# A graph attention kernel in which both runs of values stand at the step's end, and V1 ahead of the second scores

## The chip, the cores and the metric

One core of one Trainium2 chip runs the whole program. Its engines are TensorE (PE), VectorE (DVE), ScalarE (ACT), GpSimd (POOL) and SyncE (SP), which here only issues transfers. Each engine runs its own list of instructions strictly in order; between engines there are semaphores. The time is device microseconds, the median of several runs; the kernel before takes 716.02 us (715.79 to 716.83 in three runs).

## The reference

128 graphs `b`, each with 128 nodes of 256 features, go through two layers with a residual.

```
h = relu(layernorm(x))
x = x + relu(max over features of (adj @ h) + bias)       # layer 0: one number per node and graph
h = relu(layernorm(x))
q, k, v = h @ w_qkv, in 8 heads of 32
p = softmax(q k^T * scale, only where adj is not 0)
o = (p v) @ w_proj + b_proj
x = x + o + layernorm(o) * gamma + beta
```

Layer 0's `A` and `C` are the same product, since both weights are `adj`, so that only the maximum over features and the bias are left. Adding one number to a node's features leaves its layernorm as it was, and so both layers start from the same `h`.

## The kernel before

**Steps.** Four graphs (`G`) form a step; there are 32. The work is a pipeline: in step `t` the scores of step `t` are formed, the values of `t-1`, and the output projection of `t-2`; `x` of `t+2` and `t+3` is normalised and loaded. Most factors are split into a high and a low half of 16 bits, and a product is three matmuls.

**What sets the order.** For each engine a string `ORDER` lists the pieces of a step, with `FIRST` and `LAST` for the first step and for what comes after the last one (a `+` there means a step later). Each piece is a letter and a number, and a function `step` maps it to code. Within a piece `wait_ge` holds the engine until a semaphore has reached a count. Nothing else moves work.

**PE's pieces.** Q0 to Q3 (`project_qk`, line 413) form q and k of two quarters, alternately into `a_ps[0]` and `a_ps[1]`. K0, K1 (`mask_scores`, line 434) lay the mask into the four score banks `sc_ps`, S0, S1 (line 456) add the scores; from those come the row maxima. N1, E0, E1 (lines 434, 485, 495) form the same scores transposed, with the maxima subtracted, for the exponentials. P0 to P3 and Y0 to Y3 (`values`, lines 522 and 525) are the eight units of the values: p times v, and the sums of p, for four heads of one graph in each unit. R0, R1 (`spread`, line 542) lay out the reciprocals of the sums, O0 to O3 (`project_o`, line 557) project the output, L0, L1 (line 395) are layer 0, V0, V1 (line 425) form v, M0 (line 466) transposes the maxima.

**What PE waits for.** K0 waits until the first four exponentials of the step before have been taken out of the banks, since it overwrites them:

```python
                if e:
                    pe.wait_ge(p_ready, UNITS * (t - 1) + HC * (j + 1))
```

N1 waits likewise for the maxima of the first four banks (`smax_ready`), O0 for the first half of the scaled values in high and low parts (`ohi_ready` from ACT, `olo_ready` from POOL), Q2 and S0 for both parts of q and k.

**ACT's pieces.** R0 to R3 (line 618) normalise and rectify the `h` of the next step, H0 to H3 (line 626) form its high half, Q0 to Q3 (`qk_high`, line 650) take q and k out of `a_ps`, E0 to E7 (line 669) are the exponentials, C0, C1 (`o_high`, line 682) the high half of the scaled values, B (line 701) puts the bias, O (line 688) takes the projected output, V0, V1 (line 643) take v, N0 to N3 (line 661) lay the second mask, M0 (line 656) takes the maxima. A0 and Y0 (`take_pv`, line 675) take the two halves of the values out of PSUM.

**DVE's pieces.** I0 to I2 (lines 855, 858, 860, 864) invert the sums, Q0 to Q3 (line 824) form the low half of q and k behind ACT's high half, O0, O1 (line 873) scale the values, S0 to S7 (line 836) are the row maxima, L0, L1 (line 817) the maxima of layer 0, X and B are statistics, U0 and M0 finish the row maxima. F0 to F3 (`finish`) end a step of output: F0 and F2 form two tiles `t_sb` each (line 895), F1 and F3 two tiles `y_sb` (line 901).

**POOL and SP.** POOL forms the low halves of `h` (H, line 1101) and of the scaled values (C, `o_low`, line 1107), small numbers (X, N, W, K), and issues the stores (D, line 1159), which add `y_sb` to the output. For those SP copies `x` into the output beforehand (`copy_x`, line 293), loads `x` (line 306) and transposes `h` (line 322).

Of the kernel before, what the change touches and what calls it, by code (L numbers as in the profile page):

```python
# [54 lines left out]
def build(nc, x, adj, bias0, w_qkv, w_proj, b_proj, gamma, beta, out):  # L55
# [3 lines left out]
    with ExitStack() as ctx:  # L59
# [539 lines left out]
        def _(act):  # L599
# [128 lines left out]
            ORDER = ("R0 Q0 R1 H0 R2 Y0 E0 E1 E2 Q1 E3 C0 B0 Q2 H1 R3 O0 H2 H3 B1 C1 Q3 O1 B2 E4 O2 E5 B3 E6 "  # L728
                  "E7 L0 O3 V0 G0 G1 N0 N1 N2 N3 M0 A0 V1").split()
            FIRST = ("R0 R1 H0 Q0 Q1 H1 R2 R3 H2 H3 Q2 Q3 Z0 Z1 V0 V1 N0 N1 N2 N3 M0 L0").split()  # L730
            LAST = ("E0 E1 E2 E3 Y0 B0 E4 E5 E6 E7 C0 C1 A0 B1 B2 B3 G2 G3 Y0+ O0 B0+ O1 B1+ O2 B2+ C0+ O3 "
                  "C1+ B3+ G4 G5 G6 G7 O0+ O1+ O2+ O3+ J0+ J1+ W0+ W1+").split()
# [60 lines left out]
        def _(dve):  # L793
# [165 lines left out]
            LAST = ("I0 I1 I2 H3 O0 O1 I0+ I1+ I2+ B0 O0+ O1+ B1 B2 B3 A0 A1 W0 W1 B0+ B1+ A0+ W2 B2+ B3+ A1+ "  # L959
                  "W3 W2+ W3+ P0 Y0 Y1 Y2 Y3 V0+ V1+ Z0+ Z1+ Y2+ Y3+").split()  # L960
# [283 lines left out]
```

## Time and profile before

| | |
|---|---|
| median of 3 runs | 716.02 us |
| the profiled execution | 715.45 us |
| its span on the core | 713.7 us |
| mean granted clock of PE | 0.995 |
| PE busy | 688.5 us (96%), 16123 matmuls |
| DVE, ACT, POOL busy | 612.6, 586.8, 430.3 us |
| share of PE in the chain that ended last | 93% |

The profiled execution is one run of the program with every instruction recorded. Its span is the time from its first to its last instruction; what lies between span and time is outside the core's program. Busy is a share of time, not of work: PE's matmuls overlap, and their ends are modelled. In a timeline a row is one group of equal instructions in order, with its start, the time from its first start to its last end, and, in brackets, how long the engine had been idle and what released it.

### The profile page before, as it was taken

The page shows a single profiled execution, that of the slowest core. Times are in us where ns is not written, and L with a number is a line of the kernel's source. Part 1 is how long each engine was busy: PE and PEld are TensorE (multiplying, and loading weights), DVE is VectorE, ACT ScalarE, POOL GpSimd, SP SyncE. Part 2 cuts the span into 40 slices and gives each one's busy share as a digit, 9 for nine tenths or more (in the row PEclk, how much of TensorE's full clock was granted, in tenths as well). Part 3 has the DMA queues.
Part 4 walks back from the last instruction along what each step waited for, and adds up shares of the span by engine and source line. Part 5 has one row for each costly group of instructions (what it writes and reads, how often), then busy time and mean ns, then how long its engine had stood idle before and what let it go on. Part 6 is the DMA issues. An engine that isn't in the chain of part 4 may idle for free.

```text
span 713.7 us, 37757 instructions
## 1 busy us (share of the span) xinstructions
PE 688.5 (96%) x16123; PEld 525.1 (74%) x16123; DVE 612.6 (86%) x1495; ACT 586.8 (82%) x1298; POOL 430.3 (60%) x743
## 2 busy tenths in 40 slices
...
GB/s 192 102 91 91 92 119 93 93 109 104 99 113 103 81 115 98 109 103 113 86 106 102 111 92 120 90 94 108 105 99 114 100 85 115 96 77 77 33 34 60
DMA packets 107735, 70.01 MB, mean 98 GB/s; under 512 B 71856, under 2 KB 105392, under 8 KB 105648
## 3 DMA queue, kind: packets, MB, share of 16 engines
...
q8 instruction: 128, 2.10, 1.2%
...
## 4 chain that ended last, share of the span: by engine, by line
PE 93%; DVE 3%; ACT 2%; issue 1%; DMA 1%; SPq 0%; DVEq 0%
PE a_ps L413 22%; PE a_ps L425 12%; PE sum_ps L557 12%; PE pv_ps L522 9%; PE sum_ps L525 8%; PE sc_ps L456 7%; PE sc_ps L485 7%; PE a_ps L395 6%; PE sc_ps L434 5%; PE pv_ps L542 2%; PE sc_ps L495 2%; ACT p_sb L669 1%; DVE smax L836 1%; DMA adj_sb<-in_adj 1%; PE sum_ps L466 0%
## 5 line engine op out<-in xcount | busy, mean ns | idle before, releaser
L669 ACT ACTIVATE p_sb<-sc_ps 128x512 f32<-128x512 f32 x252 | 140.7, 603 | 24.4 <-PE sc_ps L495 20.6
L836 DVE TENSOR_REDUCE smax<-sc_ps 128x4 f32<-128x512 f32 x256 | 158.3, 680 | 1.9 <-PE sc_ps L456 1.8
L413 PE MATMUL a_ps<-hT,w_hi 128*128 128x512 f16 (+1 forms) x752 | 140.4, 309 | 1.1 <-DVE qk_lo L824 1.1
L1107 POOL TENSOR_TENSOR oT_lo<-oT,oT_hi 128x256 f16<-128x256 f32 x128 | 84.8, 675 | 83.5 <-ACT oT_hi L682 83.5
L824 DVE TENSOR_TENSOR qk_lo<-a_ps,qk_hi 128x512 f16<-128x512 f32 x128 | 86.2, 674 | 20.3 <-ACT qk_hi L650 19.2
L522 PE MATMUL pv_ps<-p_sb,v_sb 128*32 128x128 f32 x2000 | 102.4, 276 | 0.0
L525 PE MATMUL sum_ps<-p_sb,sel_sum 128*32 128x128 f32 x2016 | 101.9, 273 | 0.0
L661 ACT ACTIVATE sc_ps<-mask_n 128x512 f32<-128x512 bf16 x128 | 76.3, 601 | 31.0 <-DVE smax L836 31.0
L1159 POOL DMA_DIRECT2D out<-y_sb x60 | 73.0, 1217 | 42.7 <-DMA out<-in_x 25.3
L1101 POOL TENSOR_TENSOR h_parts<-h_sb,h_parts 128x256 f16<-128x256 f32 x126 | 82.2, 675 | 18.7 <-ACT h_parts L626 14.0
L413 PEld LDWEIGHTS a_ps<-hT,w_hi 128*128 128x128 f16 x752 | 69.5, 98 | 25.3 <-ACT qk_hi L650 1.5
L413 PE MATMUL a_ps<-hT,w_lo 128*128 128x512 f16 (+1 forms) x376 | 85.4, 309 | 0.0
L650 ACT ACTIVATE qk_hi<-a_ps 128x512 f16<-128x512 f32 x128 | 77.8, 608 | 2.8 <-PE a_ps L413 2.8
L618 ACT ACTIVATE h_sb<-x_sb,shift,rstd 128x256 f32<-128x256 f32 x124 | 76.1, 616 | 3.6 <-POOL shift L1094 3.6
L425 PE MATMUL a_ps<-w_hi,hT 128*128 128x256 f16 x512 | 77.1, 273 | 0.0
L688 ACT ACTIVATE o_sb<-sum_ps 128x256 f32<-128x256 f32 x120 | 46.1, 384 | 35.6 <-PE sum_ps L557 31.2
L879 DVE BATCH_NORM_STATS2 st<-o_sb 128x6 f32<-128x256 f32 x124 | 49.1, 417 | 26.3 <-ACT o_sb L688 26.3
L1131 POOL TENSOR_SCALAR w_sb<-gamma_sb,rstd 128x256 f32<-128x256 f32 x120 | 67.9, 584 | 3.1
L522 PEld LDWEIGHTS pv_ps<-p_sb,v_sb 128*32 128x32 f32 x2000 | 55.4, 109 | 9.7 <-issue 6.3
L873 DVE TENSOR_TENSOR oT<-pv_ps,pv_sb 128x512 f32<-128x512 f32 x62 | 42.9, 691 | 22.2 <-PE pv_ps L542 22.2
L525 PEld LDWEIGHTS sum_ps<-p_sb,sel_sum 128*32 128x32 f32 x2016 | 60.9, 110 | 0.0
L425 PEld LDWEIGHTS a_ps<-w_hi,hT 128*128 128x128 f16 x512 | 47.5, 98 | 18.0 <-issue 6.1
...
## 6 DMA issues: line engine op xcount, KB each, us to landing
...
hT<-h_parts SPq DMA_TRANSPOSE x33, 5.9
...
```

The source lines that it names most:

```text
L413: mm = nc.tensor.matmul(a_ps[c % 2][:].rearrange("p (b n) -> p b n", b=G)[:, half], w[:, dc, col:col + P], hT[:, par, part, half, dc], sta ...
L425: mm = nc.tensor.matmul(a_ps[i][:, bb * D:(bb + 1) * D], hT[:, par, part, 2 * i + bb, dc], w[:, dc, 2 * D:3 * D], start=(k == 0), stop=(k ...
L522: nc.tensor.matmul(values_ps(g, u // PAIR)[HD * i:HD * (i + 1), u % PAIR], v_sb[:, par, b, HD * h:HD * (h + 1)], p_half(g, j)[:, i, b], st ...
L525: mm = nc.tensor.matmul(sum_ps[HD * i:HD * (i + 1), 0], sel_sum[:, u], p_half(g, j)[:, i, b], start=False, stop=True, skip_group_check=True)
L557: mm = nc.tensor.matmul(o_ps(g, b), o[:, b, j], w[:, j], start=False, stop=True, skip_group_check=True)
L650: nc.scalar.activation(qk_hi[:, t % 2, c // 2, c % 2].rearrange("p b n -> p (b n)"), a_ps[c % 2][:], ACT.Copy).then_inc(qkhi_ready, 1)
L661: nc.scalar.activation(sc_ps[i][:], mask_n[:, 1].unsqueeze(1).to_broadcast([P, HC, N]), ACT.Copy).then_inc(laid_first, 1)
L669: nc.scalar.activation(p_half(g, j)[:, i], sc_ps[i][:], ACT.Exp, scale=SCALE).then_inc(p_ready, 1)
L824: nc.vector.tensor_tensor(qk_lo[:, t % 2, c // 2, c % 2].rearrange("p b n -> p (b n)"), a_ps[c % 2][:], qk_hi[:, t % 2, c // 2, c % 2].rea ...
L836: nc.vector.tensor_reduce(smax[:, i, 0, j], sc_ps[i][:], AX.X, ALU.max).then_inc(smax_ready, 1)
L1101: nc.gpsimd.tensor_tensor(h_parts[:, par, 1, b], h_sb[:, b], h_parts[:, par, 0, b], ALU.subtract).then_inc(hlo_ready, 1)
L1107: nc.gpsimd.tensor_tensor(oT_lo[:, b], oT[:, b], oT_hi[:, b], ALU.subtract).then_inc(olo_ready, 1)
```

## The change

The change touches all five engines; no instruction of the steady state is added or taken away.

- **PE.** Y0 to Y3 move from behind Q0 of the next step to behind P3 of the same one, so that the eight units of values stand in one run at the step's end. V1 moves from behind P3 to ahead of K1. For this Y writes `a_ps[1]` in place of `pv_ps`: it waits for ACT's copy of V1, and Q1 of the next step waits for ACT's copy of Y.
- **ACT.** `take_pv` of the second half (Y0) moves with it, from ahead of E0 to the end of the step before; V1 goes ahead of the masks N, A0 between them.
- **DVE.** I0 to I2 stand ahead of Q0. Three of the four finishes move a step later: F1 behind Q0, F2 behind Q1, F3 behind Q3.
- **POOL.** The stores follow their finishes: D0 at the step's start, D1 behind C3.
- **SP.** `copy_x` goes to the step's start and issues in two pairs, behind a product of E0 and behind S0.
- The lists for the first and for the last steps are adapted, and one wait (`clo_ready`) goes from PE to DVE.

```diff
         def values_ps(g, i):
-            return a_ps[1][:].rearrange("p (u n) -> p u n", n=N) if g == STEPS - 1 and i == 0 else pv_ps[:]
+            return a_ps[1][:].rearrange("p (u n) -> p u n", n=N) if (g == STEPS - 1) == (i == 0) else pv_ps[:]
...
                 wait(sp, copied, 16 * G * t)
                 for b in range(G):
-                    sp.wait_ge(smax_ready, UNITS * t + HC + b + 1)
+                    if b == 0:
+                        wait(sp, st_psum, DC * (t - 1) + 1 if t else 0)
+                    elif b == 2:
+                        sp.wait_ge(s_psum, DC * t + 1)
                     nc.sync.dma_start(out[G * t + b], x[G * t + b]).then_inc(copied, 16)
...
                 if c < 2:
                     wait(pe, v_ready, 2 * t - 1 + c)
+                    if c == 1:
+                        wait(pe, pv_ready, 2 * (t - 1))
...
-                elif u % PAIR == 0:
-                    pe.wait_ge(v_ready, 2 * g + b // 2 + 1)
-                    wait(pe, pv_ready, 2 * g + b // 2)
-                if u == PAIR:
-                    pe.wait_ge(clo_ready, min(g + 2, STEPS))
+                elif u == 0:
+                    pe.wait_ge(v_ready, 2 * g + 1)
+                    wait(pe, pv_ready, 2 * g)
+                elif u == PAIR:
+                    pe.wait_ge(v_ready, 2 * (g + 2))
...
-                elif kind == "Y" and d:
-                    values(t - 2, (k + 1) % SLOTS, PAIR + i)
+                elif kind == "Y" and e:
+                    values(t - 1, (k + 2) % SLOTS, PAIR + i)
...
-                elif kind == "Y" and d:
-                    take_pv(t - 2, 1)
+                elif kind == "Y" and e:
+                    take_pv(t - 1, 1)
...
-            ORDER = ("I0 Q0 I1 I2 O0 Q1 O1 Q2 S0 S1 S2 S3 Q3 B0 L0 X0 X1 L1 B1 B2 B3 G0 S4 S5 S6 S7 U0 F0 M0 "
-                  "F1 F2 F3").split()
+            ORDER = ("I0 I1 I2 Q0 F1 O0 Q1 F2 O1 Q2 S0 S1 S2 S3 Q3 F3 B0 L0 X0 X1 L1 B1 B2 B3 G0 S4 S5 S6 S7 "
+                  "U0 F0 M0").split()
...
-                elif kind == "F" and d and not (t == STEPS - 1 and i == 3):
+                elif kind == "F" and d and i == 0:
                     finish(t - 2, i)
-                elif kind == "H":
-                    finish(STEPS - 3, i)
+                elif kind == "F" and t >= 3 and i:
+                    finish(t - 3, i)
...
-                elif kind == "D" and d:
-                    store(t - 2, i)
+                elif kind == "D" and t >= 3:
+                    store(t - 3, i)
```

PE around the end of a step, before. L525 is the last product of P3, then come V1 (L425), M0 (L466), Q0 of the next step (L413) and the first unit of Y:

```order
L525 MATMUL sum_ps<-p_sb,sel_sum 32x128 x4
L425 MATMUL a_ps<-w_hi,hT 128x256 x4
L425 MATMUL a_ps<-w_lo,hT 128x256 x2
L425 MATMUL a_ps<-w_hi,hT 128x256 x4
L425 MATMUL a_ps<-w_lo,hT 128x256 x2
L466 MATMUL sum_ps<-identf,smax 128x128
L413 MATMUL a_ps<-hT,w_hi 128x256 x4
L413 MATMUL a_ps<-hT,w_lo 128x256 x2
L413 MATMUL a_ps<-hT,w_hi 128x256 x4
L413 MATMUL a_ps<-hT,w_lo 128x256 x2
L522 MATMUL pv_ps<-p_sb,v_sb 32x128 x4
```

The same place now (line numbers are those of the changed kernel: L528 and L531 are the values, L471 is M0, L418 Q0, L490 the first product of E0):

```order
L531 MATMUL sum_ps<-p_sb,sel_sum 32x128 x4
L528 MATMUL a_ps<-p_sb,v_sb 32x128 x4
L531 MATMUL sum_ps<-p_sb,sel_sum 32x128 x4
L471 MATMUL sum_ps<-identf,smax 128x128
L418 MATMUL a_ps<-hT,w_hi 128x256 x4
L418 MATMUL a_ps<-hT,w_lo 128x256 x2
L418 MATMUL a_ps<-hT,w_hi 128x256 x4
L418 MATMUL a_ps<-hT,w_lo 128x256 x2
L490 MATMUL sc_ps<-qk_hi 128x128 x4
```

Between Q0 and E0 there is nothing now, and between the values and M0 no V1.

ACT from the end of a step to the exponential E3, before. `pv_sb` is `take_pv`, `v_sb` the copy of V1, `h_sb` and `h_parts` are R and H, `qk_hi` the copies of Q0 and Q1, `p_sb` the exponentials:

```order
L675 ACTIVATE pv_sb<-pv_ps 128x512
L643 ACTIVATE v_sb<-a_ps1 128x512
L618 ACTIVATE h_sb<-x_sb,shift1,rstd1 128x256
L650 ACTIVATE qk_hi<-a_ps0 128x512
L618 ACTIVATE h_sb<-x_sb,shift1,rstd1 128x256
L626 ACTIVATE h_parts<-h_sb 128x256
L618 ACTIVATE h_sb<-x_sb,shift1,rstd1 128x256
L675 ACTIVATE pv_sb<-pv_ps 128x512
L669 ACTIVATE p_sb<-sc_ps0 128x512
L669 ACTIVATE p_sb<-sc_ps1 128x512
L669 ACTIVATE p_sb<-sc_ps2 128x512
L650 ACTIVATE qk_hi<-a_ps1 128x512
```

The same place now, from behind the copy M0 of the maxima:

```order
L680 ACTIVATE pv_sb<-a_ps1 128x512
L623 ACTIVATE h_sb<-x_sb,shift1,rstd1 128x256
L655 ACTIVATE qk_hi<-a_ps0 128x512
L623 ACTIVATE h_sb<-x_sb,shift1,rstd1 128x256
L631 ACTIVATE h_parts<-h_sb 128x256
L623 ACTIVATE h_sb<-x_sb,shift1,rstd1 128x256
L674 ACTIVATE p_sb<-sc_ps0 128x512
L674 ACTIVATE p_sb<-sc_ps1 128x512
L674 ACTIVATE p_sb<-sc_ps2 128x512
L655 ACTIVATE qk_hi<-a_ps1 128x512
L674 ACTIVATE p_sb<-sc_ps3 128x512
```

The second `take_pv` stands ahead of the first rectify; between the copy of Q0 and the exponentials there are R1, H0 and R2, as before.

DVE from the reciprocal of the sums to the first row maximum of a step, before:

```order
L855 RECIPROCAL rsum<-sum_ps 128x128
L824 TENSOR_TENSOR qk_lo<-a_ps0,qk_hi 128x512
L858 CAST rsum16<-rsum 128x128
L860 MEMSET sum_ps 128x256
L864 SCALAR_TENSOR_TENSOR rpair<-rsum16,lo_rows,rsum 128x128
L873 TENSOR_TENSOR oT<-pv_ps,pv_sb 128x512
L824 TENSOR_TENSOR qk_lo<-a_ps1,qk_hi 128x512
L873 TENSOR_TENSOR oT<-pv_ps,pv_sb 128x512
L824 TENSOR_TENSOR qk_lo<-a_ps0,qk_hi 128x512
L836 TENSOR_REDUCE smax<-sc_ps0 128x4
```

The same place now; `y_sb` is F1 and `t_sb` F2, both of the step before:

```order
L861 RECIPROCAL rsum<-sum_ps 128x128
L864 CAST rsum16<-rsum 128x128
L866 MEMSET sum_ps 128x256
L870 SCALAR_TENSOR_TENSOR rpair<-rsum16,lo_rows,rsum 128x128
L829 TENSOR_TENSOR qk_lo<-a_ps0,qk_hi 128x512
L907 SCALAR_TENSOR_TENSOR y_sb<-t_sb,base2,beta_sb 128x256 x2
L879 TENSOR_TENSOR oT<-pv_ps,pv_sb 128x512
L829 TENSOR_TENSOR qk_lo<-a_ps1,qk_hi 128x512
L901 SCALAR_TENSOR_TENSOR t_sb<-o_sb,mv2,w2_sb 128x256 x2
L879 TENSOR_TENSOR oT<-pv_ps,pv_sb 128x512
L829 TENSOR_TENSOR qk_lo<-a_ps0,qk_hi 128x512
L841 TENSOR_REDUCE smax<-sc_ps0 128x4
```

Four instructions of the finishes now stand ahead of the row maxima; before, they stood ahead of the reciprocal.

## Rows read from the trace of the kernel before

**Rows 1.** The page, shares of the engines: busy us (share of the span) xinstructions.

```profile
PE 688.5 (96%) x16123; PEld 525.1 (74%) x16123; DVE 612.6 (86%) x1495; ACT 586.8 (82%) x1298; POOL 430.3 (60%) x743
```

**Rows 2.** Busy time by windows, one step of the steady state.

```profile
core 0: us, PE busy (x) PEld busy (x) DVE busy (x) ACT busy (x) POOL busy (x), PEclk, DMA share, GB/s
344.85:366.04 21.19, 21.19 (x504) 16.25 (x502) 18.83 (x47) 18.01 (x40) 13.29 (x24) 1.00 0.54 102
```

**Rows 3.** Timeline, that step, PE: start, length, line, tiles, count.

```profile
344.85 0.60 PE L413 MATMUL a_ps<-hT,w_hi 128*128 128x256 f16 x4
...
345.94 0.38 PE L413 MATMUL a_ps<-hT,w_lo 128*128 128x256 f16 x2
346.26 0.42 PE L522 MATMUL pv_ps<-p_sb,v_sb 128*32 128x128 f32 x8
346.50 0.40 PE L525 MATMUL sum_ps<-p_sb,sel_sum 128*32 128x128 f32 x8
...
347.81 0.40 PE L525 MATMUL sum_ps<-p_sb,sel_sum 128*32 128x128 f32 x8
348.14 0.23 PE L485 MATMUL sc_ps<-qk_hi 32*128 32x128 f16 x4
...
352.32 0.43 PE L434 MATMUL sc_ps<-mask_q,identb 32*32 32x512 bf16 x16
...
353.47 0.39 PE L557 MATMUL sum_ps<-wp_hi,oT_hi 128*128 128x256 f16 x2
...
356.84 0.43 PE L434 MATMUL sc_ps<-mask_k,identb 32*32 32x512 bf16 x16
...
366.04 0.38 PE L413 MATMUL a_ps<-hT,w_hi 128*128 128x256 f16 x2
```

**Rows 4.** Timeline, that step, ACT: the copy of Q0, E3, the first `o_high`.

```profile
346.77 0.61 ACT L650 ACTIVATE qk_hi<-a_ps 128x512 f16<-128x512 f32 x1
...
351.19 0.63 ACT L669 ACTIVATE p_sb<-sc_ps 128x512 f32<-128x512 f32 x1
351.67 0.66 ACT L682 ACTIVATE oT_hi<-oT 128x512 f16<-128x512 f32 x1
```

**Rows 5.** Timeline, step 1, ACT and PE: copies of Q0 and Q1, E3, K0.

```profile
32.02 0.58 ACT L650 ACTIVATE qk_hi<-a_ps 128x512 f16<-128x512 f32 x1
...
35.22 0.61 ACT L650 ACTIVATE qk_hi<-a_ps 128x512 f16<-128x512 f32 x1
35.69 0.62 ACT L669 ACTIVATE p_sb<-sc_ps 128x512 f32<-128x512 f32 x1
...
36.36 0.44 PE L434 MATMUL sc_ps<-mask_q,identb 32*32 32x512 bf16 x16 [1.37 <-ACT p_sb L669]
```

**Rows 6.** Timeline, the step of rows 3, POOL: the first `o_low`.

```profile
352.42 0.67 POOL L1107 TENSOR_TENSOR oT_lo<-oT,oT_hi 128x256 f16<-128x256 f32 x1 [2.56 <-ACT oT_hi L682]
```

**Rows 7.** Timeline, DVE: O0, Q1, four row maxima; a pair of finishes.

```profile
350.91 0.69 DVE L873 TENSOR_TENSOR oT<-pv_ps,pv_sb 128x512 f32<-128x512 f32 x1 [0.49 <-PE pv_ps L542]
351.52 0.68 DVE L824 TENSOR_TENSOR qk_lo<-a_ps,qk_hi 128x512 f16<-128x512 f32 x1
...
353.77 2.47 DVE L836 TENSOR_REDUCE smax<-sc_ps 128x4 f32<-128x512 f32 x4
...
367.64 0.88 DVE L895 SCALAR_TENSOR_TENSOR t_sb<-o_sb,mv,w_sb 128x256 f32<-128x256 f32 x2
```

**Rows 8.** Timelines, DVE and POOL at the same time: a step's end, the tail.

```profile
365.21 0.49 POOL L1131 TENSOR_SCALAR w_sb<-gamma_sb,rstd 128x256 f32<-128x256 f32 x1
365.64 0.48 DVE L895 SCALAR_TENSOR_TENSOR t_sb<-o_sb,mv,w_sb 128x256 f32<-128x256 f32 x1
365.67 0.72 POOL L1131 TENSOR_SCALAR w_sb<-gamma_sb,rstd 128x256 f32<-128x256 f32 x1
...
705.40 0.94 POOL L1145 TENSOR_TENSOR x_sb<-x_sb,v_sb 128x256 f32<-128x256 f32 x1
705.67 0.95 DVE L920 SCALAR_TENSOR_TENSOR h_sb<-v_sb,mv_last,gamma_sb 128x256 f32<-128x256 f32 x1
```

More of the change, by code:

```diff
@@ L323, in transpose_h @@
                                             h_parts[:, par].rearrange("p a b d -> p (a b d)")).then_inc(hT_in, 16)
-            ORDER = ("X0 T0 C0").split()
+            ORDER = ("C0 X0 T0").split()
             FIRST = ("T0 X0 C0").split()
@@ L558, in project_o @@
                 mm.then_inc(o_psum, 1)
-            ORDER = ("Q0 Y0 Y1 Y2 Y3 E0 Q1 R0 Q2 R1 K0 S0 O0 Q3 L0 O1 N1 E1 O2 L1 V0 O3 K1 S1 P0 P1 P2 P3 V1 "
+            ORDER = ("Q0 E0 Q1 R0 Q2 R1 K0 S0 O0 Q3 L0 O1 N1 E1 O2 L1 V0 O3 V1 K1 S1 P0 P1 P2 P3 Y0 Y1 Y2 Y3 "
                   "M0").split()
             FIRST = ("Q2 K0 S0 Q3 L0 L1 K1 S1 V0 V1 M0").split()
-            LAST = ("E0 Y0 Y1 Y2 Y3 N1 E1 R0 P0 P2 R1 P1 P3 Y0+ Y1+ Y2+ Y3+ O0 O1 O2 R0+ R1+ O3 O0+ O1+ O2+ "
-                  "O3+").split()
+            LAST = ("E0 R0 R1 N1 E1 P0 P2 Y0 Y2 O0 P1 P3 Y1 Y3 O1 O2 R0+ R1+ O3 O0+ O1+ O2+ O3+").split()
             def step(t, kind, i, k, a, e, d, prep, norm, load):
@@ L671, in take_pv @@
             def take_pv(g, i):
-                act.wait_ge(pv_psum, UNITS * g + PAIR * (i + 1))
+                act.wait_ge(pv_psum, UNITS * g + PAIR * (i + 1) + (2 if g == STEPS - 1 and i == 0 else 0))
                 if i == 0:
@@ L724, in widen_last @@
                                      scale=rstd_last[:, G + b:G + b + 1]).then_inc(wide_last, 1)
[L728 to L732, printed above, removed]
+            ORDER = ("R0 Q0 R1 H0 R2 E0 E1 E2 Q1 E3 C0 B0 Q2 H1 R3 O0 H2 H3 B1 C1 Q3 O1 B2 E4 O2 E5 B3 E6 E7 "
+                  "L0 O3 V0 G0 G1 V1 N0 N1 N2 A0 N3 M0 Y0").split()
+            FIRST = ("R0 R1 H0 Q0 Q1 H1 R2 R3 H2 H3 Q2 Q3 Z0 Z1 L0 V0 N0 V1 N1 N2 N3 M0").split()
+            LAST = ("E0 E1 E2 E3 B0 C0 C1 E4 E5 E6 E7 B1 B2 B3 O0 B0+ A0 G2 G3 Y0 O1 B1+ O2 B2+ C0+ O3 C1+ "
+                  "B3+ G4 G5 G6 G7 O0+ O1+ O2+ O3+ J0+ J1+ W0+ W1+").split()
             def step(t, kind, i, k, a, e, d, prep, norm, load):
@@ L854, in invert_sums @@
                     dve.wait_ge(pv_psum, UNITS * (g + 1))
+                    dve.wait_ge(clo_ready, min(g + 2, STEPS))
                     nc.vector.reciprocal(rsum[:], sum_ps[:, 0, :]).then_inc(rsum_ready, 1)
@@ L952, in finish_last @@
                                                x_sb[:, g % SLOTS, b], ALU.mult, ALU.add).then_inc(y_ready, 1)
[L956 to L957 removed]
+            ORDER = ("I0 I1 I2 Q0 F1 O0 Q1 F2 O1 Q2 S0 S1 S2 S3 Q3 F3 B0 L0 X0 X1 L1 B1 B2 B3 G0 S4 S5 S6 S7 "
+                  "U0 F0 M0").split()
             FIRST = ("Q0 Q1 X0 X1 Q2 Z0 S0 S1 S2 Q3 S3 L0 L1 S4 S5 S6 S7 U0 M0 Z1").split()
[L959 to L960 removed]
+            LAST = ("I0 I1 I2 O0 F1 O1 F2 F3 I0+ I1+ I2+ B0 O0+ O1+ B1 B2 B3 A0 A1 W0 W1 B0+ B1+ A0+ W2 B2+ "
+                  "B3+ A1+ W3 W2+ W3+ P0 Y0 Y1 Y2 Y3 V0+ V1+ Z0+ Z1+ Y2+ Y3+").split()
             def step(t, kind, i, k, a, e, d, prep, norm, load):
```

5 lines of the change are left out of this document (3 added, 2 removed).

## The prediction

> **What bounds the kernel now.** I read the shares of the engines first. TensorE (PE) is busy for 96% of the span [rows 1]; then one step of the steady state by windows: its 21.19 us hold 21.19 us of PE, against 18.83 of VectorE (DVE), 18.01 of ScalarE (ACT) and 13.29 of GpSimd (POOL), and the granted clock is 1.00, the upper level of 2.4 GHz, throughout [rows 2]. So in the middle of the run nothing makes PE wait; a step takes what PE's instructions take one behind the other. The other three engines matter only where they hand something to PE, and the question is how much margin each handover has. For that I read the timeline of that step on PE [rows 3], ACT [rows 4], POOL [rows 6] and DVE [rows 7], with times counted from the first matmul of Q0 (344.85).
>
> **What PE gains.** Before, the four units of Y stood alone between Q0 and E0: from 346.26 to E0 at 348.14 is 1.88 us [rows 3]. Now they follow P directly. Inside a run a unit costs (347.81 - 346.50) / 3 = 0.437 us [rows 3], four 1.75. The difference, 0.13 us, is two of the small gaps that PE leaves when it changes the shape of its tiles. V1 moves between O3 and K1, both neighbours it fits to, and Y3 takes V1's place ahead of M0: no change. An undisturbed step would be 21.19 - 0.13 = 21.06 us.
>
> **What PE loses: cover.** Those 1.88 us of Y also stood between Q0 and everything that PE does later in the step. All of PE's starts after E0 now come 1.88 us sooner after Q0: K0 at 352.32 - 344.85 - 1.88 = 5.59, O0 at 353.47, that is 6.74, N1 at 356.84, that is 10.11 [rows 3]. What they wait for does not come 1.88 us sooner, since it hangs on Q0's own result.
>
> *The chain on ACT to K0.* Q0's last pair starts at 345.94 and takes 0.38 [rows 3], so it ends at 1.47; ACT's copy of it (line 650) can start at about 1.51. Before it started at 346.77, that is 1.92 [rows 4], only because ACT was behind. The new order takes one piece of some 0.48 from ahead of it, 1.44, so it is PE that now releases it. From there ACT has the same instructions as in step 1 of the kernel before, where there was no Y and no `take_pv` either: copy 32.02, E3 at 35.69, and PE's K0 at 36.36, behind an idle stretch of 1.37 that ACT's line 669 ended [rows 5]. That is 36.36 - 32.02 = 4.34 from the copy to K0. K0 can come at 1.51 + 4.34 = 5.85, not 5.59: PE waits 0.26. Moving `take_pv` out of this chain was worth its 0.48; taking Y from PE cost 1.88.
>
> *On to O0.* O0 needs POOL's first `o_low`, which needs ACT's first `o_high`, behind E3. From E3 at 351.19 to POOL's end at 352.42 + 0.67 is 1.90 [rows 4, 6]; E3 is 35.69 - 32.02 = 3.67 behind the copy [rows 5]. So 1.51 + 3.67 + 1.90 = 7.08, with 0.06 to PE 7.14, against 6.74: the wait since Q0 is 0.40 in all. These waits don't add; the largest counts.
>
> *On to N1, by DVE.* N1 needs the row maxima of the first four score tiles. ACT's copy of Q1 is 35.22 - 32.02 = 3.20 behind Q0's and takes 0.61 [rows 5]: DVE can start on it at 5.35. Then DVE has the low half of Q1 (0.61, the distance 350.91 to 351.52), the second finish, new here (two instructions of 0.40 each, of a pair that takes 0.88), O1 and Q2 (0.61 each), the four maxima (2.47) [rows 7], and 0.06 to PE: 5.35 + 5.16 = 10.51 against 10.11. Again 0.40.
>
> *Two engines at one port.* The second finish and POOL's `o_low` now fall together: its second instruction starts at 5.35 + 0.61 + 0.40 = 6.36, `o_low` at 1.51 + 3.67 + (352.42 - 351.19) = 6.41. The trace shows what such a pair costs. A POOL instruction that started at 365.67, 0.03 behind a finish of DVE, took 0.72 where its neighbour took 0.49, and the finish kept its 0.48; one of DVE that started at 705.67, while POOL's 705.40 ran, took 0.95 and ended 0.28 after POOL's end [rows 8]. So the first to start keeps its time, the other waits. DVE leads by 0.05: I let POOL pay, 0.72 - 0.49 = 0.23, and O0 comes 0.40 + 0.23 = 0.63 late. The Trainium skill, SBUF — State Buffer, section "Who interferes with whom", says that a DVE instruction with two inputs in SBUF and a GpSimd instruction that reads SBUF exclude each other, and the one that issues first holds the port for its whole length. The trace agrees, with the 0.72 and the 0.95 above. By that rule POOL pays here, as in my sum; were it DVE's to pay, the first rival's time would follow.
>
> **Edits that I cost at nothing.** The first finish (0.88, a pair as in [rows 7]) lies behind Q0's low half and ahead of O0, whose input comes from R0 behind E0 and Q1: covered, and if not, it is 0.1 or 0.2 on the way to N1. The third, behind Q3, delays the maxima of layer 0 and with them V1, which now stands ahead of K1; I count it as just covered by the 0.63 of delay that V1 has as well, and if that fails it costs up to its half, 0.4 a step. Y in `a_ps[1]` waits for ACT's copy of V1, with P's 1.75 us and K1 and S1 between; Q1 waits for ACT's copy of Y, which stands ahead of ACT's copy of Q0 (1.51), while Q1 comes behind all of E0. On POOL the first store now stands ahead of `o_low`; it follows the first finish, some 4 us after Q0, and has until 6.41; late, it delays O0 by as much. On SP the copies of x now stand ahead of the loads of x and the transpose, but the later pair waits for S0, and the loads wait for the maxima behind S0 anyway.
>
> **Start and end.** The Y of the last full step moves forward into the loop: step 1 gains four units, 1.75, and the tail loses them. In step 1 the shorter way on ACT from M0 to K0 and the earlier `lay_first` give back part of the 1.37 of [rows 5]: I take +0.9 (from +0.4 to +1.75). In the tail the spreads R0 and R1 now come without cover: I take -1.2 (from -1.75 to 0).
>
> **The sum.** 28 steps (3 to 30) at -0.13 + 0.63 = +0.50: 14.0. Step 2 has no finish, so 0.40 - 0.13 = +0.3; step 31 has no rectify ahead of E0 on ACT, so about 0. With +0.9 and -1.2 it is +14.0. The profiled execution took 715.45, 1.75 more than its span, and lies 0.57 below the median of 716.02 that is compared: 716.0 + 14.0 = 730 us.
>
> **Rivals.**
> - *POOL wins the port* (its chain could be 0.05 shorter than I think). Then DVE's second instruction ends 0.28 behind `o_low`, at 7.36 and not 6.84, and N1 comes 0.40 + 0.52 = 0.92 late. 28 x 0.79 = 22.1, and the ends: 738. For it: the lead of 0.05 is no more than my rounding. Against: the order that the rows give.
> - *The port costs nothing.* The two just miss each other; 0.40 late, 29 x 0.27 - 0.3: 723.5. For it: pieces that only touch.
> - *Only K0 waits*, if DVE and POOL keep pace: 0.26 late, 29 x 0.13: 719.5.
> - *The cover holds, and it is faster.* If ACT gets from Q0 to K0 in 4.08 (5.59 - 1.51) and DVE as well, only the 0.13 is left: 30 x 0.13 = 3.9, with the ends 712. It decides at 0.13 of wait per step. Against it stands step 1, which shows 4.34 for the very same row of instructions.
> - *No difference*: a wait of exactly about 0.13 a step, or the change in PE's order gains more than I read.
> - *V1 waits as well*, 0.4 on top: 740 to 745.
>
> **Chances.** Forecast 0.40; POOL wins 0.22; no price at the port 0.15; only K0 0.07; cover holds 0.07; no difference 0.03; V1 too or more 0.06. The likeliest is 730. The range reaches from 718, below the case of K0 alone, to 739, above that of POOL: about 0.84 of the chances with their spread of some 2 us each. About 0.2% is what can be told from no change here. Faster has 0.07, within 0.2% 0.03, slower 0.90.
>
> **What would show it.** In the profile after: PE busy below 96%, and in its waits K0 (the mask lines) released by ACT's exponentials, O0 by POOL's `oT_lo`, N1 by DVE's `smax`, about 29 times each where they wait; a step of 21.7 us; E0 straight behind Q0 with a gap as ahead of Y before; ACT's copy of Q0 idle ahead of it, released by PE; POOL's first `o_low` near 0.9 us, or the second instruction of the second finish near 1.0 if POOL wins. If a step is 21.06 us and PE never waits, the argument on cover is wrong; if the step is 21.3 to 21.5, that on the port is.

## The result, and the profile of the changed kernel

The changed kernel takes 746.3 us (median of four runs, 745.6 to 746.6) against 716.05 before: 1.042 times as long, with a 95% interval from 1.0407 to 1.0433. It is slower, as forecast, but by 30 us and not by 14. The profiled execution of it has a span of 744.8 us against 713.7, 31.1 more; the working below is made on that difference.

Shares of the engines on the page, to be read against [rows 1]:

```profile
PE 696.6 (94%) x16123; PEld 529.5 (71%) x16123; DVE 621.6 (83%) x1495; ACT 586.9 (79%) x1298; POOL 419.2 (56%) x743
```

One step by windows, with the columns of [rows 2]; it begins at Q0 (358.42) and ends at the next one:

```profile
358.41:380.52 22.11, 21.38 (x503) 16.36 (x502) 18.96 (x46) 18.01 (x40) 12.91 (x23) 1.00 0.54 98
```

The step is 22.11 us long instead of 21.19, at the same granted clock of 1.00, and PE is no longer busy all through it: it waits. Where, the timeline of PE shows (start, length, line, tiles, count):

```profile
358.42 0.60 PE L418 MATMUL a_ps<-hT,w_hi 128*128 128x256 f16 x4
...
363.66 0.39 PE L548 MATMUL pv_ps<-rpair,sel_row 128*128 128x128 f16 x4
364.29 0.44 PE L439 MATMUL sc_ps<-mask_q,identb 32*32 32x512 bf16 x16 [0.24 <-ACT p_sb L674]
...
365.29 0.22 PE L461 MATMUL sc_ps<-qk_lo,qk_hi 32*128 32x128 f16 x4
365.89 0.38 PE L563 MATMUL sum_ps<-wp_hi,oT_hi 128*128 128x256 f16 x2 [0.38 <-issue]
...
373.68 0.38 PE L563 MATMUL sum_ps<-wp_hi,oT_lo 128*128 128x256 f16 x2
374.16 0.61 PE L430 MATMUL a_ps<-w_hi,hT 128*128 128x256 f16 x4
```

K0 (L439) starts 5.87 us after Q0, O0 (L563) 7.47, and V1 (L430) follows O3's last group by 0.48. Without waits K0 would stand at 5.59 and O0 at 6.74, by [rows 3] and the working of the prediction. Counted by the distance from start to start, and against the same places where nothing waits, the three waits are 0.31 at K0 (PE is ready for it 0.03 sooner than the 5.59), 0.45 more at O0 and 0.27 more at V1: 1.03 us a step. What released them stands in the timelines of ACT, POOL and DVE of the same step:

```profile
359.93 0.60 ACT L655 ACTIVATE qk_hi<-a_ps 128x512 f16<-128x512 f32 x1
...
363.62 0.62 ACT L674 ACTIVATE p_sb<-sc_ps 128x512 f32<-128x512 f32 x1
364.10 0.66 ACT L687 ACTIVATE oT_hi<-oT 128x512 f16<-128x512 f32 x1
...
364.85 0.95 POOL L1113 TENSOR_TENSOR oT_lo<-oT,oT_hi 128x256 f16<-128x256 f32 x1 [0.55 <-ACT oT_hi L687]
...
368.90 1.30 POOL L1113 TENSOR_TENSOR oT_lo<-oT,oT_hi 128x256 f16<-128x256 f32 x2
...
364.39 0.87 DVE L901 SCALAR_TENSOR_TENSOR t_sb<-o_sb,mv,w_sb 128x256 f32<-128x256 f32 x2
...
369.08 0.69 DVE L829 TENSOR_TENSOR qk_lo<-a_ps,qk_hi 128x512 f16<-128x512 f32 x1 [0.23 <-ACT qk_hi L655]
369.69 1.19 DVE L907 SCALAR_TENSOR_TENSOR y_sb<-t_sb,base,beta_sb 128x256 f32<-128x256 f32 x2
...
373.45 0.66 DVE L822 TENSOR_REDUCE amax<-a_ps 128x2 f32<-128x512 f32 x1
```

ACT's copy of Q0 starts 1.51 after Q0 instead of 1.92 [rows 4], and 3.69 later comes E3 (3.67 in [rows 5]). POOL's first `o_low` takes 0.95 instead of the 0.67 of [rows 6], while DVE's second finish keeps its 0.87: POOL pays at the port, as forecast, and does so in each of the 28 steps (0.94 or 0.95). The third finish, on the other hand, takes 1.19, since its first half meets POOL's last `o_low`. V1 needs the second maximum of layer 0 (`amax`), which stands behind that finish on DVE: it ends at 374.11, and V1 starts at 374.16.

Two places outside the steady state are new. In step 31 DVE's second finish takes 3.50 us instead of 0.87, and PE loses 2.3 us behind it (it waits 1.36 for the low half of Q2 and 0.83 for row maxima):

```profile
695.10 3.50 DVE L901 SCALAR_TENSOR_TENSOR t_sb<-o_sb,mv,w_sb 128x256 f32<-128x256 f32 x2
...
694.40 1.22 POOL L1165 DMA_DIRECT2D out<-y_sb  x1 [5.67 <-DVE y_sb L907]
695.43 1.53 POOL L1113 TENSOR_TENSOR oT_lo<-oT,oT_hi 128x256 f16<-128x256 f32 x2
696.70 1.60 POOL L1143 TENSOR_TENSOR x_sb<-x_sb,beta_sb 128x256 f32<-128x256 f32 x2
```

POOL runs four instructions one right behind the other, a row in what follows, until 698.30, and only 0.30 behind them does DVE's come to its end. And in the tail PE runs at the lower of its two clock levels. Windows from the last M0 on:

```profile
713.08:716.02 2.94, 1.51 (x69) 1.04 (x66) 2.08 (x6) 2.25 (x6) 0.67 (x2) 1.00 0.03 6
716.02:723.40 7.38, 6.59 (x152) 5.29 (x152) 6.91 (x8) 5.30 (x12) 3.80 (x5) 0.54 0.26 38
723.40:733.70 10.30, 8.31 (x128) 6.45 (x120) 7.10 (x18) 8.19 (x22) 6.85 (x9) 1.00 0.20 28
```

PE stood still for half of the first stretch, since R0 has lost its cover; in the second the granted clock is 0.54 on average (2.4 GHz is 1.00, 1.2 GHz is 0.50). In that stretch, too, DVE's second finish is held:

```profile
718.45 4.12 DVE L901 SCALAR_TENSOR_TENSOR t_sb<-o_sb,mv,w_sb 128x256 f32<-128x256 f32 x2
...
718.49 1.22 POOL L1165 DMA_DIRECT2D out<-y_sb  x1 [4.74 <-DVE y_sb L907]
719.30 2.98 POOL L1113 TENSOR_TENSOR oT_lo<-oT,oT_hi 128x256 f16<-128x256 f32 x4
```

The second of its two instructions starts at 718.85 and takes 3.73, to 0.29 behind the end of POOL's row.

Where the 31.1 us went, from M0 to M0: start and step 1 +1.2, step 2 +0.35, steps 3 to 29 27 x 0.915 = +24.7, step 30 +0.6, step 31 +2.3, the tail, from the last M0 to DVE's last instruction, +2.0 (29.2 us instead of 27.2).

### The profile page after: what moved, and what is told of

Its sections match the earlier page's. It is cut to its first block, busy times and chain, and to the rows that moved or that the text cites. A ratio compares the mean times of both kernels' runs of the same rounds, so it can differ in the third digit from the quotient of the medians.

```text
span 744.8 us, 37793 instructions
## 1 busy us (share of the span) xinstructions
PE 696.6 (94%) x16123; PEld 529.5 (71%) x16123; DVE 621.6 (83%) x1495; ACT 586.9 (79%) x1298; POOL 419.2 (56%) x743
## 4 chain that ended last, share of the span: by engine, by line
PE 41%; ACT 26%; DVE 20%; issue 11%; DMA 0%; POOL 0%; DVEq 0%; SPq 0%; ACTq 0%; POOLq 0%
PE sum_ps L531 7%; ACT p_sb L674 7%; PE a_ps L430 7%; PE sc_ps L461 6%; ACT h_sb L623 6%; DVE st L810 5%; DVE amax L822 4%; PE pv_ps L528 4%; DVE y_sb L907 4%; PE sum_ps L563 4%; PE a_ps L528 4%; PE sc_ps L439 3%; ACT h_parts L631 3%; ACT qk_hi L655 2%; ACT pv_sb L680 2%
## 5 line engine op out<-in xcount | busy, mean ns | idle before, releaser
L674 ACT ACTIVATE p_sb<-sc_ps 128x512 f32<-128x512 f32 x252 | 139.9, 599 | 21.9 <-PE sc_ps L500 21.9
L418 PE MATMUL a_ps<-hT,w_hi 128*128 128x512 f16 (+1 forms) x752 | 140.4, 309 | 1.1 <-DVE qk_lo L829 1.1
L1113 POOL TENSOR_TENSOR oT_lo<-oT,oT_hi 128x256 f16<-128x256 f32 x128 | 92.5, 745 | 29.0 <-ACT oT_hi L687 29.0
L531 PE MATMUL sum_ps<-p_sb,sel_sum 128*32 128x128 f32 x2016 | 101.5, 273 | 0.0
L418 PEld LDWEIGHTS a_ps<-hT,w_hi 128*128 128x128 f16 x752 | 71.2, 100 | 25.4 <-ACT qk_hi L655 1.5
L418 PE MATMUL a_ps<-hT,w_lo 128*128 128x512 f16 (+1 forms) x376 | 85.4, 309 | 0.0
L430 PE MATMUL a_ps<-w_hi,hT 128*128 128x256 f16 x512 | 77.1, 273 | 2.8
L623 ACT ACTIVATE h_sb<-x_sb,shift,rstd 128x256 f32<-128x256 f32 x124 | 74.5, 603 | 3.6 <-POOL shift L1100 3.6
L693 ACT ACTIVATE o_sb<-sum_ps 128x256 f32<-128x256 f32 x120 | 45.6, 380 | 29.1 <-PE sum_ps L563 21.9
L430 PEld LDWEIGHTS a_ps<-w_hi,hT 128*128 128x128 f16 x512 | 47.0, 98 | 23.2 <-DVE amax L822 17.9
L907 DVE SCALAR_TENSOR_TENSOR y_sb<-t_sb,base,beta_sb 128x256 f32<-128x256 f32 x120 | 61.2, 550 | 0.0
L531 PEld LDWEIGHTS sum_ps<-p_sb,sel_sum 128*32 128x32 f32 x2016 | 60.6, 110 | 0.0
L901 DVE SCALAR_TENSOR_TENSOR t_sb<-o_sb,mv,w_sb 128x256 f32<-128x256 f32 x120 | 58.4, 528 | 0.0
L1137 POOL TENSOR_SCALAR w_sb<-gamma_sb,rstd 128x256 f32<-128x256 f32 x120 | 56.4, 488 | 3.1
L563 PE MATMUL sum_ps<-wp_hi,oT_hi 128*128 128x256 f16 x240 | 46.0, 273 | 10.9 <-issue 10.8
L528 PE MATMUL pv_ps<-p_sb,v_sb 128*32 128x128 f32 x1008 | 51.5, 276 | 0.0
```

The lines of the kernel that those rows point to most:

```text
L418: mm = nc.tensor.matmul(a_ps[c % 2][:].rearrange("p (b n) -> p b n", b=G)[:, half], w[:, dc, col:col + P], hT[:, par, part, half, dc], sta ...
L430: mm = nc.tensor.matmul(a_ps[i][:, bb * D:(bb + 1) * D], hT[:, par, part, 2 * i + bb, dc], w[:, dc, 2 * D:3 * D], start=(k == 0), stop=(k ...
L528: nc.tensor.matmul(values_ps(g, u // PAIR)[HD * i:HD * (i + 1), u % PAIR], v_sb[:, par, b, HD * h:HD * (h + 1)], p_half(g, j)[:, i, b], st ...
L531: mm = nc.tensor.matmul(sum_ps[HD * i:HD * (i + 1), 0], sel_sum[:, u], p_half(g, j)[:, i, b], start=False, stop=True, skip_group_check=True)
L623: nc.scalar.activation(h_sb[:, b], x_sb[:, par, b], ACT.Relu, bias=shift1[:, par, b:b + 1], scale=rstd1[:, par, b:b + 1]).then_inc(h_ready, 1)
L674: nc.scalar.activation(p_half(g, j)[:, i], sc_ps[i][:], ACT.Exp, scale=SCALE).then_inc(p_ready, 1)
```

## The experiments

All comparisons are with the kernel before on the same chip, whose median was 715.3 to 717.0 in the five groups of runs. The letters are those of the orders; a step is the distance from M0 to M0.

**1. The second finish early** (f2_early).

```diff
-            ORDER = ("I0 I1 I2 Q0 F1 O0 Q1 F2 O1 Q2 ...
+            ORDER = ("I0 I1 I2 Q0 F1 O0 F2 Q1 O1 Q2 ...
```

> The changed kernel (746.3 us, step 22.11) with DVE's second finish ahead of Q1 instead of behind it; nothing else moves. Theory A (the loss is cover and the port of DVE and POOL): the finish then ends about 5.7 us after Q0, before POOL's first o_low starts at 6.4, so that o_low takes 0.67 again and not 0.95; PE's O0 starts 0.27 earlier, K0's wait (0.31 a step) and V1's stay: 28 x 0.27 = 7.6, and DVE is no longer held for 3 us in step 31 and PE loses no 2.3 there: 746.3 - 9.9 = 736. Theory B (the loss sits in V1's new place or in the bank that Y and V1 share): no difference, 746. Theory C (DVE is simply too busy with the added pieces): N1 waits instead, 746 or above.

Measured: 737.05 us, ratio 1.0273 [1.0255, 1.0291], a step of 21.82; step 31, too, takes only 21.52. POOL's first `o_low` is back to its time:

```profile
362.23 0.67 POOL L1113 TENSOR_TENSOR oT_lo<-oT,oT_hi 128x256 f16<-128x256 f32 x1 [0.54 <-ACT oT_hi L687]
```

The meeting at the port costs 0.29 a step, and 2.0 of the 2.3 of step 31 (23.50 in the changed kernel).

**2. The third finish late** (f3_late).

```diff
-  Q3 F3 B0 L0 X0 X1 L1 B1     (DVE)        C2 C3 D1 B2 ... B7 X0 N0     (POOL)
+  Q3 B0 L0 X0 X1 L1 F3 B1     (DVE)        C2 C3 B2 ... B7 X0 D1 N0     (POOL)
```

> The changed kernel with DVE's third finish behind the second maximum of layer 0 instead of ahead of the first, and POOL's second store behind the reciprocal root of x instead of ahead of it. Theory A: V1 waits 0.27 a step for that maximum, of which the finish with its stall at the port is 0.79; the wait goes, and K0 and O0 keep theirs: a step of 21.84, 28 x 0.27 = 7.6, 738.7 us. If the maximum is not what V1 waits for (theory B, a bank still held by its reader): 746. Theory C: the third finish now meets POOL's power function, 1 us long, and delays the last statistics and with them the widening that the next first finish needs: slower, 748 to 750.

Measured: 741.5 us, 1.0338 [1.0321, 1.0356]. The wait at V1 is gone (V1 follows O3's last group by 0.22), and the steps of the second half take 21.82, as expected:

```profile
374.06 0.38 PE L563 MATMUL sum_ps<-wp_hi,oT_lo 128*128 128x256 f16 x2
374.28 0.60 PE L430 MATMUL a_ps<-w_hi,hT 128*128 128x256 f16 x4
```

Nine early steps took 21.9 to 22.9, because PE's Q0 stopped in its middle for up to 1.2 us there; that ate 3.7 of the 7.6 us. What Q0 waited for, the trace does not name.

**3. V1 behind S1** (v1_later).

```diff
-  L1 V0 O3 V1 K1 S1 P0
+  L1 V0 O3 K1 S1 V1 P0
```

> The changed kernel with v's second half behind S1 instead of ahead of K1 on PE. Theory A: the maximum of layer 0 is long there, the wait of 0.27 a step goes; but V1 now stands between shapes that it does not share, one more change of shape of about 0.1: a net gain of 0.17 a step, 28 x 0.17 = 4.8, 741.5 us. Theory B (V1's early place costs nothing): 28 x 0.1 = 2.8 slower, 749. Theory C: Y writes the bank that V1 left and now waits for ACT's copy of it, since only P stands between: 0.3 and more a step, 750 or above.

Measured: 741.6 us, 1.0338 [1.0322, 1.0353], a step of 21.93: 0.18 less, as worked out. V1's wait was real, and Y does not wait for `a_ps[1]` even with V1 directly ahead of P.

**4. ACT's chain shortened** (act_f2), with the second finish early.

```diff
-  R0 Q0 R1 H0 R2 E0 E1 E2 Q1 E3 C0 B0 Q2 H1 R3       (ACT)      D0 C0 H0 H1 C1      (POOL)
+  R0 Q0 R1 E0 E1 E2 Q1 E3 C0 B0 Q2 H0 R2 H1 R3       (ACT)      D0 C0 C1 H0 H1      (POOL)
```

> The changed kernel with the second finish ahead of Q1 on DVE, and on ACT one h_high and one rectify taken from between the copy of Q0 and the exponentials to behind the copy of Q2 (on POOL the second o_low then stands ahead of the first two h_low). Theory A (the chain on ACT from Q0's copy to the fourth exponential sets K0, and with POOL's o_low O0): the fourth exponential ends about 5.1 us after Q0 and not 5.8, K0 (5.59) and O0 (6.74) no longer wait, 0.31 + 0.45 a step; but V1 then comes 0.76 sooner, while DVE's maximum of layer 0 comes only some 0.4 sooner, so V1 waits 0.6: a step of about 21.7, 746.3 - 28 x 0.41 - 2.3 = 732.5. If waits simply added up (each removed by itself), a step of 21.4: 724. Theory B (the chain is set by DVE or by PE's own order): no better than the kernel with the second finish moved alone.

Measured: 730.25 us, 1.0183 [1.0168, 1.0198], a step of 21.67. The size is as expected, the way to it is not. K0 and O0 no longer wait. But S0 now does, as it needs the low half of Q1, which DVE forms behind the second finish:

```profile
357.48 0.43 PE L439 MATMUL sc_ps<-mask_q,identb 32*32 32x512 bf16 x16
358.30 0.24 PE L461 MATMUL sc_ps<-qk_hi 32*128 32x128 f16 x4 [0.38 <-ACT qk_hi L655]
```

K0 to S0 is 0.82 instead of 0.37, which is 0.45 of new wait, and V1 keeps 0.14. (The releaser that the view names, ACT's copy, had long been done.) Waits do not add up: one removed uncovers another.

**5. PE kept busy in the tail** (tail_fill). Eleven products of `w_hi` and `hT` into a free bank.

```diff
+                for n in range(count):
+                    nc.tensor.matmul(a_ps[1][:].rearrange("p (b n) -> p b n", b=G), w_hi[:, 0, 0:P],
+                                     hT[:, 0, 0, :, 0], start=True, stop=True)
...
-            LAST = ("E0 R0 R1 N1
+            LAST = ("E0 B0 R0 B1 R1 N1
```

> The changed kernel with eleven matmuls more behind the last step, whose result nobody reads: seven ahead of the spread R0 and four ahead of R1, where PE stands still for 1.64 and 1.01 us. Theory A (the clock falls because PE stood still there, and the stretch of 7.4 us that follows ran at 0.50 to 0.61 for that): the granted clock stays at 1.00 there, and the tail, 29.2 us, is some 2.5 shorter (up to 3.5, as the exponentials and DVE's scaling between the groups do not shorten): 743.8 us. Theory B (the tail is set by DVE, whose t_sb took 3.73 us at the port): the clock may rise, the time does not: 746.3.

Measured: 746.7 us, 1.0432 [1.0413, 1.0452]: no difference. Windows of the tail:

```profile
716.60:723.70 7.10, 7.10 (x222) 5.56 (x224) 6.66 (x8) 5.57 (x14) 3.81 (x5) 1.00 0.32 39
723.70:727.60 3.90, 1.80 (x28) 1.21 (x18) 3.64 (x4) 3.51 (x9) 3.08 (x4) 1.00 0.40 45
727.60:733.60 6.00, 4.00 (x23) 2.80 (x24) 4.83 (x14) 3.17 (x8) 2.68 (x5) 0.54 0.11 19
```

Timelines of DVE and POOL in the second of these:

```profile
725.46 2.52 DVE L878 SCALAR_TENSOR_TENSOR rpair<-rsum,lo_rows 128x128 f16<-128x128 f16 x1
...
724.51 1.19 POOL L1173 DMA_DIRECT2D out<-y_sb  x1 [1.64 <-DVE y_sb L915]
725.30 2.52 POOL L1159 TENSOR_TENSOR x_sb<-x_sb,o_sb 128x256 f32<-128x256 f32 x3
```

The clock stays up there, and the values are done 2.7 us sooner behind the last M0. But DVE's `rpair`, 0.28 us by itself, then takes 2.52, held by three sums of POOL in a row; PE stands still for it, and the clock falls there instead. Theory B had the cause, by another instruction than the one it named.

**6. SP's part undone** (sp_back).

```diff
-                    if b == 0:
-                        wait(sp, st_psum, DC * (t - 1) + 1 if t else 0)
-                    elif b == 2:
-                        sp.wait_ge(s_psum, DC * t + 1)
+                    sp.wait_ge(smax_ready, UNITS * t + HC + b + 1)
...
-            ORDER = ("C0 X0 T0").split()
+            ORDER = ("X0 T0 C0").split()
```

> The changed kernel with SP's part undone: the copies of x again behind the loads of x and the transpose, one for each of the last four row maxima. Both theories of the step (cover and port; V1's place) say no difference, 746.3 within 1 us, as nothing in the trace waits for SP. A rival that puts part of the loss on the transfers (the copies ahead of the transpose delay it by some 1.7 us, and the added traffic slows the stores) says up to 3 us less.

Measured: 746.1 us, 1.0422 [1.0406, 1.0438]. No difference.

**7. The finishes back in their old place** (finish_back), with the stores and the lists of the tail; PE, ACT and SP as changed.

```diff
-  I0 I1 I2 Q0 F1 O0 Q1 F2 O1 ... Q3 F3 B0 ... U0 F0 M0
+  I0 Q0 I1 I2 O0 Q1 O1 ... Q3 B0 ... U0 F0 M0 F1 F2 F3
```

> The changed kernel with the finishes and stores where they were: all four behind the step's last maximum, ahead of the reciprocal, and in the same step's round. Y now ends directly ahead of M0, so the reciprocal no longer has 3 us of other work on PE to wait for: three pieces of 0.8 stand ahead of it, rpair ends at 5.35 us after Q0 and PE's spread R0 (3.73) waits 1.7 us; all other waits of the step are covered by that one. A step of 22.8, 762 us (755 to 768). If the moved finishes are themselves what costs the time (rival): faster than 746.

Measured: 765.1 us, 1.0693 [1.0673, 1.0712], a step of 22.72. PE's R0 waits:

```profile
373.10 0.40 PE L548 MATMUL pv_ps<-rpair,sel_row 128*128 128x128 f16 x4 [1.48 <-DVE rpair L870]
```

So with Y at the step's end the finishes had to move; their new places only have a price as well.

**8. The finishes alone, on the kernel before** (finish_alone), with their stores, in the tail too.

```diff
-  I0 Q0 I1 I2 O0 Q1 O1 Q2 S0 S1 S2 S3 Q3 B0 ... U0 F0 M0 F1 F2 F3      (DVE; stores D0 D1 behind K0)
+  I0 Q0 I1 I2 F1 O0 Q1 F2 O1 Q2 S0 S1 S2 S3 Q3 F3 B0 ... U0 F0 M0      (DVE; stores D0 D1 behind C3)
```

> One part of the change alone, on the kernel before: the three finishes a step later (behind I2, Q1 and Q3 on DVE), the stores behind the last o_low on POOL; PE, ACT and SP as before, so that Y still stands between Q0 and E0. If the lost cover is all there is, the pieces of 0.88 us are hidden here: 716 to 718. Theory A adds the port: the second t_sb would start at 7.9 us after Q0, POOL's row of four (o_low, two h_low, o_low) at 7.6, so t_sb ends at 10.4, the maxima at 14.1 and N1 comes 2.2 us late: 23.4 a step and 778 us.

Measured: 740.2 us, 1.0336 [1.0311, 1.0362], a step of 21.61, a tail of 33.0, and one step of 27.2: there POOL stands still for 6.1 us between its two stores, and PE waits 4.2 behind it; what held the store, the trace does not name. Both forecasts miss. Even under Y's cover the finishes put 0.42 on N1. But DVE is held for one instruction only:

```profile
359.08 1.29 DVE L895 SCALAR_TENSOR_TENSOR t_sb<-o_sb,mv,w_sb 128x256 f32<-128x256 f32 x2
...
359.31 0.77 POOL L1106 TENSOR_TENSOR oT_lo<-oT,oT_hi 128x256 f16<-128x256 f32 x1 [6.57 <-ACT oT_hi L682]
360.05 1.48 POOL L1100 TENSOR_TENSOR h_parts<-h_sb,h_parts 128x256 f16<-128x256 f32 x2
```

DVE's pair ends 0.29 behind the end of the first of POOL's four, and POOL's second takes 0.85 instead of 0.66: here the two engines take turns.

**9. ACT's chain shortened, the second finish left behind Q1** (act_chain). ACT and POOL as in 4, DVE as in the changed kernel.

> The changed kernel with ACT's and POOL's order of the experiment on the chain of ACT, but with DVE's second finish left behind Q1. POOL's o_low then starts at 5.7 us after Q0 and stands in a row of four instructions until 8.2; DVE's second t_sb comes at 5.75. Theory A (whoever is first keeps the port, and POOL hands it back only where it pauses): t_sb takes 2.7 us instead of 0.48, N1 comes 2 us late, a step of about 23.2 and 776 us. If DVE lost only to the instruction that runs (0.5 us): N1 late by 0.1 at most and V1 by 0.6: 21.7, 731. Theory B (ports play no part): 730, as with the second finish early.

Measured: 781.3 us, 1.0921 [1.0903, 1.0938], a step of 23.41. PE waits 1.4 at L0 and 0.9 at N1, behind a finish of 3.39 us:

```profile
379.73 3.39 DVE L901 SCALAR_TENSOR_TENSOR t_sb<-o_sb,mv,w_sb 128x256 f32<-128x256 f32 x2
...
379.02 1.23 POOL L1165 DMA_DIRECT2D out<-y_sb  x1 [5.72 <-DVE y_sb L907]
380.05 1.54 POOL L1113 TENSOR_TENSOR oT_lo<-oT,oT_hi 128x256 f16<-128x256 f32 x2
381.33 1.50 POOL L1107 TENSOR_TENSOR h_parts<-h_sb,h_parts 128x256 f16<-128x256 f32 x2
```

Here DVE is held through all four. In every such case (step 31, the tail, `rpair` in 5, this one) the row starts while a store of POOL is still being issued; in the steps of 8 there is no store ahead of it.

**10. The same with the store moved from ahead of the row** (act_chain_d0).

```diff
-  D0 C0 C1 H0 H1 B0 B1 H2 H3 C2 C3 D1
+  C0 C1 H0 H1 B0 B1 H2 H3 C2 C3 D0 D1
```

> The kernel of the experiment with ACT's order and the second finish left behind Q1 (781 us, DVE's t_sb 3.0 us in each step), with one more move: POOL's first store goes from ahead of its row of o_low, o_low, h_low, h_low to behind the last o_low. The row itself, and DVE's place against it, stay. Theory D (a row of POOL keeps the port over several instructions only where it begins while a store is still being issued, as in all slow cases so far): t_sb loses to one instruction, ends 0.3 us behind it and takes 0.6 to 0.9; N1 is at most 0.2 late, V1 0.3 to 0.5: a step of 21.4 to 21.6, 726 to 732 us. Theory A as it stood (any row without a pause keeps the port): t_sb 2.8 to 3.0, no change, 781.

Measured: 728.1 us, 1.017 [1.0153, 1.0187], a step of 21.50: 53 us less, from one DMA issue in another place of POOL's list.

```profile
355.05 1.29 DVE L901 SCALAR_TENSOR_TENSOR t_sb<-o_sb,mv,w_sb 128x256 f32<-128x256 f32 x2
...
355.37 1.50 POOL L1113 TENSOR_TENSOR oT_lo<-oT,oT_hi 128x256 f16<-128x256 f32 x2 [6.89 <-ACT oT_hi L687]
356.83 1.30 POOL L1107 TENSOR_TENSOR h_parts<-h_sb,h_parts 128x256 f16<-128x256 f32 x2
```

The row is the same one of four. Theory D holds. One step took 24.05, again with 6.0 us of POOL standing still between its two stores.

**11. Everything together** (best_c, and best_d with SP undone as well). The second finish takes the first one's place ahead of O0; the first and third go behind L1, where DVE waited for PE; the stores go to the end of POOL's list; ACT as in 4; the filling products as in 5.

```diff
-  I0 I1 I2 Q0 F1 O0 Q1 F2 O1 Q2 ... Q3 F3 B0 L0 X0 X1 L1 B1              (DVE)
+  I0 I1 I2 Q0 F2 O0 Q1 O1 Q2 ... Q3 B0 L0 X0 X1 L1 F1 F3 B1              (DVE)
-  D0 C0 H0 H1 C1 B0 B1 H2 H3 C2 C3 D1 B2 ... K0                          (POOL)
+  C0 C1 H0 H1 B0 B1 H2 H3 C2 C3 B2 ... K0 D0 D1                          (POOL)
```

> Everything that the experiments so far point to, in one kernel: ACT's order with one h_high and one rectify behind the copy of Q2; on DVE the half finish that reads o_sb (the second) in the gap ahead of O0, and the first and third behind the second maximum of layer 0, where DVE waits 1.26 us for PE; on POOL both o_low of the first half ahead of the h_low, and both stores at the step's end; and the eleven filling matmuls in the tail. Theory A: no wait on PE is left in a step, 21.19 - 0.14 + 0.06 = 21.11 us, 28 x -0.08 = -2.2 against the kernel before; start, step 31 and tail +1 in all: 715 us (713 to 718). Theory B (each wait that goes uncovers another one; N1, S0 or S1 wait now): a step of 21.3 to 21.5, 720 to 726.

> The kernel of all the experiments together, with SP's part undone as well, so that the loads of x and the transpose leave ahead of the copies. Where the stores at the step's end meet the transpose (Q0 waits for it in some steps), this one is faster, by up to 4 us; otherwise the same, 715 us.

Measured: 717.5 us both, 1.0022 [1.0012, 1.0032] and 1.0023 [1.0015, 1.0032]. A step is 21.07 and no wait on PE is left in it; but the tail takes 31.7, since the finishes of step 29 there stand in O1's way, waiting for an earlier store, and are then held by POOL's row (3.68 us for one `t_sb`).

**12. The same with the tail ordered** (best_e).

```diff
-  LAST = I0 I1 I2 O0 F1 O1 F2 F3 I0+             (DVE)
+  LAST = I0 I1 I2 F2 O0 O1 F1 F3 I0+             (DVE)
-  LAST = D0 C0 C1 C2 C3 D1 A0 A1 A2 C0+ C1+ C2+ C3+ A3          (POOL)
+  LAST = C0 C1 C2 C3 D0 D1 C0+ C1+ C2+ C3+ A0 A1 A2 A3          (POOL)
```

> The kernel of all the experiments together (717.5 us, of which the stretch behind the last maximum takes 31.7 against 27.2 in the kernel before) with the tail put in another order: on DVE the second finish ahead of O0, the first and third behind O1, so that no engine's work for PE stands behind a finish that waits for an earlier store or for the port; on POOL the two stores behind the four o_low, and the three sums with o_sb behind the next four o_low, so that they do not meet DVE's rpair. Theory A (the tail is set by DVE's pieces with two inputs in SBUF, which starve while POOL runs its own back to back: t_sb 3.7 us, rpair 2.5): values end 10.2 us behind the last maximum and R0 of the last step follows at about 12.5; the tail is 27.5 us, 713 us in all, below the kernel before. Theory B (the tail is set by the clock, which falls later instead): 29.5 us or more, 715 to 717.

Measured: 712.5 us, 0.9956 [0.9942, 0.9971]: below both kernels, the one before by 0.4%. One step, and all from the last M0 on:

```profile
344.07:365.14 21.07, 21.07 (x503) 16.44 (x502) 19.19 (x47) 17.93 (x40) 13.20 (x25) 1.00 0.62 103
681.08:708.50 27.42, 17.65 (x352) 12.51 (x348) 22.93 (x56) 17.99 (x43) 16.85 (x21) 0.84 0.37 63
```

## Why the prediction was right and where it failed

- **What PE gains: right.** 0.13 was forecast and a step of 21.06 without waits; the step without waits in 12, with the same order on PE, is 21.07.
- **Cover lost on the way to K0: right.** K0 was put at 5.85 after Q0 and came at 5.87. Experiment 4 confirms the chain: with less ahead of the exponentials on ACT the wait goes.
- **O0 and the port: right in kind, short in size.** POOL pays, as chosen among the rivals, by a lead of 0.06 us. That the choice came out was in part luck: the prediction calls its lead of 0.05 "no more than my rounding". The term of 0.63 measured 0.76: POOL paid 0.28 and not 0.23, PE followed POOL by 0.09 and not 0.06, and the rest is hundredths (`o_low` started at 6.43 and not 6.41, and PE was ready 0.03 sooner). 28 x 0.13 = 3.6 us of the miss. N1, put at 0.40 as well, did not wait. The rule of the Trainium skill, SBUF — State Buffer, section "Who interferes with whom", that the first to issue holds the port, agrees with 0.95 for 0.67 here, and with the return to 0.67 in 1; in the tail the trace does not agree (last section).
- **"I count it as just covered" at V1: wrong.** This is the step that failed most. The prediction took V1 to be safe because V1 itself comes 0.63 later; in fact DVE's maximum was later still, and PE waited 0.27. On DVE's way there Q3's low half waited 0.23 for a copy of ACT that followed the late O0, and the third finish lost 0.32 at the port, a second meeting that was not looked for. 28 x 0.27 = 7.6 us. Experiment 2 shows it: with the finish behind the maximum, the wait goes. The rival "V1 waits as well" had the mechanism, with chance 0.06 and a price of up to 0.4.
- **Step 31 "about 0": wrong, 2.3.** There ACT has no rectify ahead of E0, so `o_low` comes sooner than DVE's finish, and the order at the port that the sum rested on turns round. Losing it cost 2.6 us (3.10 for 0.48) and not the 0.5 of the rival, as the row stood behind a store; 10 shows what the store does.
- **The tail, -1.2: wrong, +2.0.** That R0 lost its cover was seen; that a store, a row and a finish meet there was not, nor that the clock would fall. How the 3.2 us divide between the two is not settled: 5 takes away the fall of the clock at that place and gains nothing, as the port takes over; 12 orders the port as well and brings 27.4.
- **Start and step 2: about right**, 1.2 forecast, 1.5 measured.

In sum the steps gave 25.3 where 14.0 stood (11.3 of the miss), the two ends 5.5, start and step 2 0.3: 17.1 us, on spans.
